# A third quarter of four heads' weights moves from VectorE to ScalarE and GpSimd

**Trace summary.** How to read it: one execution, slowest core, us unless ns; L and a number is a source line. 1 busy time by engine, 2 the same in 40 slices (tenths; PEclk the granted TensorE clock), 3 DMA queues, 4 the chain that set the end, 5 groups by cost and what they waited for, 6 DMA issues and landing times.

```text
span 167.0 us, 2930 instructions; the slowest of 8 cores (162.1 to 167.0 us)
## 1 busy us (share of the span) xinstructions
PE 145.4 (87%) x1122; PEld 102.0 (61%) x1122; DVE 118.0 (71%) x244; ACT 87.0 (52%) x145; POOL 60.4 (36%) x66
## 2 busy tenths in 40 slices
PE   7799796296957999699999999998798769999994
PEld 7664395184857678466566656665557646465664
DVE  1345798777386467999999999999155357887651
ACT  3430795032510186789898988888512206743330
POOL 4500005632056301477766667676681010000000
PEclk9999999958795558999999999999999999888885
DMA  6899998659999899796000000004990000000000
GB/s 88 180 381 299 319 325 313 198 179 171 190 188 159 108 149 102 316 418 230 20 4 0 0 4 2 0 6 98 216 188 4 0 0 0 0 4 0 0 6 4
DMA packets 3806, 20.32 MB, mean 122 GB/s; under 512 B 624, under 2 KB 880, under 8 KB 2800
## 3 DMA queue, kind: packets, MB, share of 16 engines
q1 hardware_dynamic: 3792, 20.13, 49.1%
HBM read 18.54 MB, written 1.59 MB: 121 GB/s over the span
## 4 chain that ended last, share of the span: by engine, by line
PE 65%; DVE 13%; issue 8%; DMA 7%; ACT 2%; POOL 1%; SPq 1%; POOLq 0%; DVEq 0%; ACTq 0%
PE ps L1048 17%; PE ps L1067 9%; DMA early<-in_mask 7%; PE ps L885 6%; PE ps L1163 6%; PE ps L1029 5%; DVE xn L541 4%; PE ps L1010 3%; PE ps L934 2%; PE ps L1183 2%; PE ps L1190 2%; DVE lg L722 2%; PE ps L1172 2%; PE ps L1198 1%; POOL rstd L304 1%
## 5 line engine op out<-in xcount | busy, mean ns | idle before, releaser
L349 POOL TENSOR_TENSOR weighted<-pc,g_t 128x512 f32<-128x512 f32 x30 | 37.8, 1281 | 26.6 <-ACT pc L440 26.6
L722 DVE CUSTOM_DVE_ANT_0 lg<-ps,mask 128x2048 f32<-128x2048 f32 x16 | 36.7, 2291 | 5.3 <-PE ps L1029 4.8
L431 ACT ACTIVATE lg<-lg,cols 128x2048 f32<-128x2048 f32 x16 | 32.1, 2006 | 8.3 <-DVE cols L722 8.1
L1048 PE MATMUL ps<-start,lg 128*128 128x128 f32 x256 | 34.6, 280 | 0.9 <-ACT lg L431 0.9
L1048 PEld LDWEIGHTS ps<-start,lg 128*128 128x128 f32 x256 | 27.7, 141 | 12.6 <-issue 7.5
L732 DVE TENSOR_TENSOR weighted<-ps,g_t 128x512 f32<-128x512 f32 x34 | 21.7, 683 | 2.8 <-PE ps L1048 2.8
L885 PE MATMUL ps<-ones 128*128 128x128 f32 x116 | 20.9, 346 | 1.0 <-POOL ones L306 1.0
L885 PEld LDWEIGHTS ps<-ones 128*128 128x128 f32 x116 | 19.8, 259 | 2.6 <-issue 1.6
L1067 PE MATMUL ps<-weighted,v 128*32 128x256 f32 x256 | 16.7, 384 | 0.0
L440 ACT ACTIVATE pc<-ps 128x512 f32<-128x512 f32 x30 | 16.2, 582 | 0.9 <-PE ps L1048 0.9
L304 POOL TENSOR_TENSOR rstd<-ve,minus_half 128x1 f32<-128x1 f32 x6 | 3.3, 544 | 27.0 <-DVE ve L537 27.0
(11 more groups left out here) (231 smaller groups left out, 228.3 us busy)
## 6 DMA issues: line engine op xcount, KB each, us to landing
keys_space<-k_dram SPq DMA_DIRECT2D x2, 1152.0 KB
early<-in_wu SPq DMA_DIRECT2D x1, 2048.0 KB, 31.2
context<-in_wg SPq DMA_DIRECT2D x1, 2048.0 KB, 37.5
keys_space<-in_bgu SPq DMA_DIRECT2D x2, 1024.0 KB, 10.7
k_dram<-saved SPq DMA_DIRECT2D x6, 256.0 KB, 3.4
context<-in_ctx_t SPq DMA_DIRECT2D x2, 512.0 KB, 8.3
early<-in_mask SPq DMA_DIRECT2D x2, 512.0 KB, 9.8
context<-in_ctx_r SPq DMA_DIRECT2D x1, 1024.0 KB, 13.1
```

Of the source, the lines that this page charges most:

```text
L349: pool.tensor_tensor(weights[i // 2 % 2][:, 4 * q:4 * q + 4, i % 2, :], pc[:, n % COPIES, :].rearrange("p (c n) -> p c n", c=4), g_t[:, 4 ...
L431: act.activation(ring[i % 3], ring[i % 3], ACT.Exp, bias=mn[:, i % 3:i % 3 + 1], scale=-1.0, accum_out=den1[:, i:i + 1]).then_inc(s["exp_r ...
L722: dve.tensor_tensor_reduce(ring[i % 3], ps[:, 0:4, :].rearrange("p a n -> p (a n)"), mask1[:, :], 1.0, FAR, ALU.add, ALU.min, mn[:, i % 3: ...
L1048: ins = tp(ps[:, bank, n * 128:(n + 1) * 128], ring[i % 3][:, c * 128:(c + 1) * 128], ident)
```

**Starting point.**

| | us |
|---|---|
| median of 3 runs | 168.09 (166.94 to 168.84) |
| the profiled execution, its time | 169.08 |
| the profiled execution, span of the slowest core (core 5) | 167.0 |
| spans of the 8 cores in it | 162.1 to 167.0 |
| TensorE busy in the span | 145.4 (87%) |
| VectorE busy | 118.0 (71%) |
| ScalarE busy | 87.0 (52%) |
| GpSimd busy | 60.4 (36%) |
| L722, mask and extreme, x16 | 36.7, 2.291 each |
| L732, product by VectorE, x34 | 21.7, 0.683 each |
| L440, copy by ScalarE, x30 | 16.2, 0.582 each |
| L349, product by GpSimd, x30 | 37.8, 1.281 each |

**Reference program.**

```python
q, k, v = split_heads(query @ wq + bq), split_heads(key_in @ wk + bk), split_heads(value @ wv + bv)
logits = jnp.einsum('bhqd,bhkd->bhqk', q, k) / sqrt(dh) + (1 - mask)[:, None] * -1e9
attn = jax.nn.softmax(logits, axis=-1)
attn = attn * group_prob[:, None, :, :]          # (2, 128, 2048), the same for all heads
out = jnp.einsum('bhqk,bhkd->bhqd', attn, v)
```

**Modification.**

```diff
-VIA_COPY = tuple((i, q) for i in range(HEADS - 1) for q in (2, 3))
+VIA_COPY = tuple((i, q) for i in range(HEADS - 1) for q in ((1, 2, 3) if i % 4 == 1 else (2, 3)))
 ON_VECTOR = tuple((i, q) for i in range(HEADS) for q in range(4) if (i, q) not in VIA_COPY)
```

**Effect.** New time over old: 1.0102, so slower.

| | before | after |
|---|---|---|
| median, us | 168.12 (26 runs) | 169.68 (26 runs) |
| ratio to before | | 1.0102, 95% interval 1.0072 to 1.0133 |
| profiled execution, its time | 169.08 | 169.81 |
| span of the slowest core | 167.0 (core 5) | 167.7 (core 0) |
| spans of the 8 cores | 162.1 to 167.0 | 163.1 to 167.7 |

The kernel became slower by 1.0%, about 1.7 us by the ratio (0.0102 x 168.1). The page of the kernel after shows that the work moved as intended: VectorE is busy for 115.2 us and not 118.0, ScalarE for 88.8 and not 87.0, GpSimd for 65.2 and not 60.4.

The account below looks back on a forecast made before the run. TensorE was taken to set the pace in the heads' stage, by little. VectorE's relief 0, head 1 +0.5 us, heads 5, 9 and 13 +0.1 together: +0.6 us, 168.7 us, between 167.3 and 170.0.

Parts of the forecast that it names:

- VectorE's relief: Heads' stage: four products removed from VectorE, 4 x 0.64 = 2.6 us, give back 0 in the steady stretch.
- Half a microsecond in head 1: Head 2's first transposes wait for ScalarE's copy of head 1's quarter 1, starting about 71.05, not 70.53: +0.5 us.
- The rival that was named: Heads 5, 9, 13 each cost 0.5 us like head 1, next exponential pushed too: 170.3 us; slower by over 1%: 0.12.
- GpSimd's longer queue: Head 5: 3 x 1.26 us from 85.12 until 88.9, two thirds of a microsecond late, caught up within the following head.

**Why the prediction was right about the place and too low on the cost.**

**The main cause.** The kernel became 1.0% slower (ratio 1.0102, 1.0072 to 1.0133) because of one of the four moved quarters, that of head 1. Its bank is now read by ScalarE, behind the exponential of head 2, and TensorE, which needs that bank for head 2's first transposes, stands idle for 1.44 us there and not 0.87. That costs about 0.5 us on every core, and on some of the cores the granted clock falls from 1.00 to 0.50 (2.4 to 1.2 GHz) in that idle time and takes another 1.4 us. With the quarter moved in head 1 alone the ratio is 1.0107; in heads 5, 9 and 13 alone it is 0.9994; with the wait alone, and no quarter moved, the time rises as well (169.39 against 167.07 us, in four runs). With all four quarters moved and only that one copy put ahead of the exponential, the wait is back at 0.87 us, no core falls, and the ratio is 1.0023.

**VectorE's relief was put at nothing: right.** The reason given was that TensorE sets the pace, VectorE's 97% notwithstanding. From head 3 to head 15 TensorE is busy throughout in both kernels, 40.55 and 40.60 us, while VectorE goes from 39.25 to 37.43. With the wait of head 1 removed (its copy put ahead of the exponential) and all four products still taken from VectorE the ratio is 1.0023, 0.9971 to 1.0074.

**Half a microsecond in head 1, not absorbed: right in itself.** Forecast was a start of head 2's transposes 0.5 us later. The wait grew by 0.57 us. Head 3 follows 0.08 us sooner where the clock stays, as the 12 transposes take 1.54 us there and not 1.63, so that 0.49 is left: (5.17 + 3.60) - (4.60 + 3.68).

**What failed is the price of that wait.** The sum took the idle time at its own length, "+0.5 us, just where TensorE becomes the bound", and left out what an idle TensorE does to its clock. Where it fell, the 12 transposes took 2.79 us and not 1.54, and the next scores 0.79 and not 0.61: 1.25 + 0.18 = 1.43 us. With the idle time filled by six matmuls that feed nothing, the wait for the bank as long as with the change, none of the eight cores fell in the one execution that was traced, and the ratio was 1.0036. That is the missing term: the forecast was +0.6 us, the ratio says +1.7 (0.0102 x 168.1), between the 0.5 us of a core that keeps its clock and the 1.9 of one that loses it. That it lies near the upper end fits a metric that is the slowest of eight cores, four of which lost the clock in the profiled execution; but how the 1.7 us divide between the two terms was not measured. Core 0, which lost it there, was the slowest at 167.7 us, and core 4, which kept it, came next at 167.0, as the stages around the heads differ from core to core too. The time was inside the range of 167.3 to 170.0, but the odds were off: 0.83 on within 1%, 0.12 on slower by more, and the outcome sits on that line, its interval on both sides of it. The Trainium skill, in "TensorE: Matmul & The Clock Gate", Part 1 on the HAM clock gate, says of the gate that "the default state is throttled, and activity releases the throttle"; the trace agrees, as the clock falls to 0.50 while TensorE is idle and is back at 0.98 once it has worked again for a while. By that rule alone an idle TensorE was a reason to count more than the wait itself. The trace of the kernel before gave no such sign: its wait of 0.87 us in the same place leaves the clock at 1.00 on all eight cores.

**The rival that was named did not come.** It was that heads 5, 9 and 13 each lose the same 0.5 us, their margins being 0.1 us. They held: with the quarter moved in these heads alone, the stretch from head 3 to the end of the heads grew by 0.03 us on the mean of eight cores. ScalarE's queue in head 9, core 0 after, shows how. The three copies (L440) and the copy of a pair of finished heads (L446) are through at 103.67 us, 0.15 us after VectorE has the extreme that the next exponential (L431) needs, at 103.52; so the longer queue pushes that exponential by some 0.1 us only. Head 10's transposes start at 102.70 and head 11's at 106.51, both with no wait:

```profile
101.97 1.55 ACT L440 ACTIVATE pc<-ps 128x512 f32<-128x512 f32 x3
103.41 0.39 ACT L446 ACTIVATE heads_sb<-ps 128x256 f32<-128x256 f32 x1
103.67 2.02 ACT L431 ACTIVATE lg<-lg,cols 128x2048 f32<-128x2048 f32 x1
```

**GpSimd's longer queue, expected to be caught up in the next head: right.** On core 0 after it multiplies the three quarters of head 1 and the two of head 2 without a break, 6.22 us from 71.84, then stands idle again; the same five take 6.25 us at head 5. No matmul waits for it in 60 to 125 us; two weight loads, which run ahead of the matmuls, wait 0.3 us in all. Its lag at head 5 was put at two thirds of a microsecond: in the trace before the next copy ends near 88.6 us, so that the 88.9 reckoned for GpSimd is 0.3 us behind it.

**What stays open.** Why some cores fall after 1.44 us of idle time and others not was not tried. The share of cores varied: 4, 3 and 2 of 8 in the three traces with that wait, one traced execution of each kernel. The size is known less well than the place: with the wait alone the ratio was 1.0183 (1.0128 to 1.0238), above the 1.0102 of the change, in four runs.

**What to carry to other kernels.**

An engine that is 97% busy need not be the bound if another one next to it never waits: look for whom it waits, and take work from the one that waits for nobody. Before moving the reader of a buffer to another engine, look where its instruction will stand in that engine's program, above all in the first rounds of a pipeline, where the slack of the steady rounds does not exist yet; one round of four made the whole loss here, and moving one copy ahead of the long instruction took it away. An idle time of TensorE is priced with the clock it may cost behind it, and where the metric is the slowest of several cores, by the core that loses it.

**What the runs showed of the hardware.**

- A wait of TensorE of 0.87 us ahead of head 2 left the granted clock at full speed on every core, in 32 traces of a core (four executions of eight cores). One of 1.40 to 1.44 us brought it to 0.50 in 9 of 24 (three executions). Both kinds had another 0.47 us of idle time some 2 us earlier. With the same stretch filled by six small matmuls it was 0 of 8.
- At the lower clock 12 transposes took 2.79 us and not 1.54, and the fall cost 1.4 to 1.5 us from head 2's transposes to head 3's, some 2.5 times the 0.57 us of idle time in excess. With the wait alone it was 1.6 us on one of the two cores that fell; on the other the stretch was 1.9 us longer, but that holds a wait of 0.53 us for a DMA of the keys.
- Two kernels measured in four runs each gave 1.0123 and 1.0183; the first of them gave 0.9994 in 13. For the first the trace, taken stretch by stretch, had said so at once: to heads 2 and 3 its eight cores agree with the kernel before within 0.02 us, but for one core of before.
